# Edge pairs laid along a path of blocks and node tiles, Q made beside the first scores, links moved to GpSimd

## The diff under test

The pairs now lie along a path: each pair goes one block or one node tile further than the one before, so that there are always 196 + 25 - 1 = 220, and a pair never needs a node tile above its own number. The arithmetic for the list gets shorter by five small DVE operations. The selection is multiplied with the tables behind tile 22 of the K and V projections and before Q, and the event `tables` comes then. Only five Q tiles are made before the loop (`Q_FIRST`). The other 20 are made inside it: two a pair beside pairs 0 to 4, one a pair beside pairs 5 to 14 (`q_tiles_at`, `pieces_beside`). The x tiles lie at other places of `ring`, where no gather comes before their Q is done. `breaks` moves on DVE ahead of the loop. `links` moves to POOL, between the fourth gathered quad and the fifth. ACT zeroes `acc` in five parts between its last Q pieces. The table rows go to HBM ahead of the last store of K and V. The first part of x is four tiles in two DMAs, not three in one, and Wq comes in two DMAs.

```diff
-assert -(-E // BLK) + NODE_TILES - 1 <= PAIRS and ET * P >= E
+
+
+assert -(-E // BLK) + NODE_TILES - 1 == PAIRS and E % BLK and ET * P >= E
...
-CNT_AT, DIAG_AT = 15, 21
-SEL_AT, DST_AT = 2, 8
+CNT_AT, DIAG_AT, SEL_AT, TABS_AT = 15, 21, 23, 24
+Q_FIRST, Q_TWICE = 5, 5
 REL_AT = 4
 BRK_AT = 4
-X_PARTS = ((0, 3), (3, 12), (12, 25))
-X_RUN = 3
+X_PARTS = ((0, 4), (4, 12), (12, 25))
+X_RUN = 2
...
-            return bank[2 + t % 4][:, 0:D]
+            return bank[3 + t % 3][:, 0:D]
+
+        def q_tiles_at(p):
+
+            if p < Q_TWICE:
+                return range(Q_FIRST + 2 * p, Q_FIRST + 2 * p + 2)
+            return range(min(NODE_TILES, Q_FIRST + Q_TWICE + p), min(NODE_TILES, Q_FIRST + Q_TWICE + p + 1))
...
+        X_UNITS = [place(g) + 1 for g in range(DEPTH, DEPTH + 12)]
+
         def x_tile(t):
-            lane, run, u = t // (4 * X_RUN), t % (4 * X_RUN) // X_RUN, t % X_RUN
-            return ring[:, lane, (STRIDE * run + 2 + u) * D:(STRIDE * run + 3 + u) * D]
+            return x_run(t - t % X_RUN)[:, t % X_RUN, :]
         def x_run(t):
-            n = min(X_RUN, NODE_TILES - t)
-            lane, run = t // (4 * X_RUN), t % (4 * X_RUN) // X_RUN
-            return ring[:, lane, (STRIDE * run + 2) * D:(STRIDE * run + 2 + n) * D].rearrange("p (t c) -> p t c", c=D)
-
-        assert [place(g) for g in range(DEPTH)] == [STRIDE * g for g in range(DEPTH)] and STRIDE == X_RUN + 2
-        w_q = ring[:, 2, 3 * D:5 * D].rearrange("p (k n) -> p k n", k=KC)
+            if t + 1 == NODE_TILES:
+                return x_end
+            unit = X_UNITS[t // X_RUN]
+            return ring[:, 0:2, unit * D:(unit + 1) * D]
...
+        x_end = carve(wv_flat, D).rearrange("p (t c) -> p t c", t=1)
+        w_q = [a[:, :, :].rearrange("p i c -> p (i c)") for a in (ends2, wgt)]
...
-            for g in range(DEPTH):
+
+            def links():
+                event("ends").wait(pool)
+                pool.memset(hop_f[:, :, STEPS:], 0.0)
+                pool.memset(link_f[:, :, STEPS:], 0.0)
+                pool.memset(link_f[:, 0, 0:1], 0.0)
+                c(pool.memset(link_f[:, 1, STEPS - 1:STEPS], 0.0))
+                c(pool.tensor_copy(link_f[:, 1, 0:STEPS - 1], link_f[:, 0, 1:STEPS]))
+                c(pool.tensor_tensor(hop_f[:, 1, 0:STEPS], hop_f[:, 0, 0:STEPS], link_f[:, 1, 0:STEPS], ALU.mult))
+                c(pool.tensor_tensor(hop_f[:, 0, 0:STEPS], hop_f[:, 0, 0:STEPS], link_f[:, 0, 0:STEPS], ALU.mult))
+                c(pool.tensor_scalar(hop[:, :, :], hop_f[:, :, :], -1.0, BIG, ALU.add, ALU.mult))
+                c(pool.tensor_scalar(link_f[:, :, :], link_f[:, :, :], -1.0, BIG, ALU.add, ALU.mult))
+
+                for i in range(2):
+                    c(pool.tensor_scalar(link[:, i, :], link_f[:, i, :], odd_row[:, i + 1:i + 2], None, ALU.add))
+                event("diffs").set(pool)
+
+            for g in range(DEPTH - 1):
                 gather(g)
+            pool.wait_ge(s_pe, 4)
+            gather(DEPTH - 1)
+            links()
...
+            n_j, c_j, inc, exc, a_j = (rowm[:, i, 0:NODE_TILES] for i in range(2, 7))
+            c(v.tensor_copy(rowi[:, 0, :], bank[6][:, 0:NT]))
+            c(v.tensor_scalar(rowi[:, 1, :], rowi[:, 0, :], BLK.bit_length() - 1, None, ALU.arith_shift_right))
+            c(v.tensor_copy(rowm[:, 0, :], rowi[:, 1, :]))
+            lo, hi = rowm[:, 0, 0:NODE_TILES], rowm[:, 0, 1:NT]
+            c(v.scalar_tensor_tensor(out=c_j, in0=hi, scalar=1.0, in1=lo, op0=ALU.add, op1=ALU.subtract))
             c(v.memset(n_j, 1.0))
...
-            pieces_of_q(0, SEL_AT)
+            c(v.tensor_reduce(odd_row[:, 0:1], ident[:, 1::CS], AX.X, ALU.add))
+            c(v.tensor_scalar(odd_row[:, 1:2], odd_row[:, 0:1], -3.0 * BIG, None, ALU.mult))
+            c(v.tensor_scalar(odd_row[:, 2:3], odd_row[:, 0:1], -1.0, 3.0 * BIG, ALU.add, ALU.mult))
...
+            v.wait_ge(s_pe, 4)
             c(v.scalar_tensor_tensor(out=dloc[:, :], in0=rows[:, 1, :], scalar=-float(P), in1=bank[7][:, 0:STEPS], op0=ALU.mult, op1=ALU.add))
+            event("dloc").set(v)
...
+            v.wait_ge(s_pe, 5)
+            c(v.tensor_copy(rowst[:, :, :, :], bank[2].bitcast(BF16)[0:PP, :].rearrange("p (i q c) -> p i q c", i=2, q=4)))
+            event("rowst").set(v)
...
-            pieces_of_q(SEL_AT, DST_AT)
-
-            v.wait_ge(s_pe, 4)
-            c(v.tensor_copy(rowst[:, :, :, :], bank[7].bitcast(BF16)[0:PP, :].rearrange("p (i q c) -> p i q c", i=2, q=4)))
-            event("rowst").set(v)
-            v.wait_ge(s_pe, 5)
+            v.wait_ge(s_pe, 6)
...
-            pieces_of_q(DST_AT, NODE_TILES + 1)
-
-            def breaks():
...
+            v.tensor_tensor(link_f[:, 0, 1:STEPS], d_first[:, 1:STEPS], hop_f[:, 1, 0:STEPS - 1], ALU.is_equal)
+            c(v.tensor_tensor(hop_f[:, 0, 0:STEPS], d_first, hop_f[:, 1, 0:STEPS], ALU.is_equal))
+            event("ends").set(v)
...
+            def pieces_beside(p):
+                for t in q_tiles_at(p - 2) if p > 1 else (Q_FIRST - 1,) if p else ():
+                    low_piece(t)
+                for t in q_tiles_at(p - 1) if p else ():
+                    rest_of_q(t)
+
             tiles = []
+            pieces_of_q(0, Q_FIRST)
...
+                pieces_beside(4 * o)
...
-                if o == 0:
-                    breaks()
-                if o == 1:
-                    links()
...
+                if t + 1 == NODE_TILES:
+                    event("rowst").wait(sp)
+                    for i, table in enumerate((t_rows, d_rows)):
+                        sp.dma_start(table.rearrange("(q p) c -> p q c", p=PP), rowst[:, i, :, :]).then_inc(s_rows, 16)
                 s_kv.wait(sp, t)
                 sp.dma_start(kv_table[t * P:(t + 1) * P, :], kvq[:, t % NS, :]).then_inc(s_kst[t % NS], 16)
-            event("rowst").wait(sp)
-            for i, table in enumerate((t_rows, d_rows)):
-                sp.dma_start(table.rearrange("(q p) c -> p q c", p=PP), rowst[:, i, :, :]).then_inc(s_rows, 16)
...
-            act.dma_start(w_q, A["Wq"].rearrange("(c p) n -> p c n", p=P)).then_inc(s_w, 16)
+            for k in range(KC):
+                act.dma_start(w_q[k], A["Wq"][k * P:(k + 1) * P, :]).then_inc(s_w, 16)
...
+                if i == NODE_TILES - 5:
+                    event("diffs").wait(act)
+                k = i - (NODE_TILES - 5)
+                if 0 <= k < 5:
+                    ins = act.activation(acc_flat[:, k * ZEROED:(k + 1) * ZEROED], ones[:, 0:1].to_broadcast([P, ZEROED]), ACT.Copy, scale=0.0)
+            ins.then_inc(s_act, 1)
+            act.wait_ge(s_act, 4)
+            event("acc_0").set(act)
...
-                s_rest.wait(pe, t - 4)
+                s_rest.wait(pe, t - 3)
...
-            projections(DIAG_AT, NODE_TILES)
-            event("bq").wait(pe)
-            s_ev.wait(pe, NODE_TILES - 1)
-            queries_of_nodes(0, SEL_AT)
+            projections(DIAG_AT, SEL_AT)
             event("sel").wait(pe)
-            for i in (1, 0):
-                if i == 0:
-                    event("pairs").wait(pe)
+            event("pairs").wait(pe)
+            for i in range(2):
                 for q in range(EQ):
                     ins = pe.matmul(bank[6 + i][:, 0:STEPS], tab_f[:, i, q, :], sel[:, q, :], start=(q == 0), stop=(q == EQ - 1))
-            ins.then_inc(s_pe, 1)
-            queries_of_nodes(SEL_AT, DST_AT)
-
-            event("dval").wait(pe)
-            tabs = bank[7].bitcast(BF16)[0:PP, :].rearrange("p (i q c) -> p i q c", i=2, q=4)
+                ins.then_inc(s_pe, 1)
+            projections(SEL_AT, TABS_AT)
+
+            event("dloc").wait(pe)
+            tabs = bank[2].bitcast(BF16)[0:PP, :].rearrange("p (i q c) -> p i q c", i=2, q=4)
             for i, a in enumerate((typ, dloc)):
                 for q in range(4):
                     ins = pe.transpose(tabs[:, i, q, :], a[:, q * PP:(q + 1) * PP], identb[:, :])
             ins.then_inc(s_pe, 1)
+            projections(TABS_AT, NODE_TILES)
...
+            s_ev.wait(pe, NODE_TILES - 1)
+            queries_of_nodes(0, Q_FIRST)
...
+                s_lo.wait(pe, min(p, NODE_TILES - 1))
...
-            s_lo.wait(pe, NODE_TILES - 1)
             q_tiles = []
+            event("ends").wait(pe)
+            relations(0)
             for p in range(AHEAD):
                 queries(p)
-            relations(0)
             for o in range(LAST_OCT):
                 for i in range(4):
+                    for t in q_tiles_at(4 * o + i):
+                        project_q(t)
```

77 lines of the change are left out of this document (29 added, 48 removed).

## What the kernel has to compute

```python
Q, K, V = (enh @ Wq + bq, enh @ Wk + bk, enh @ Wv + bv)      # (N, 4 heads, 64)
mod_k  = K[src] + 0.2 * rel_w[edge_type][:, None, :]
scores = einsum('ehd,ehd->eh', Q[dst], mod_k) / 8
w      = softmax of scores over the edges of each dst
agg    = segment_sum(w[:, :, None] * V[src], dst)
x = x + layernorm(where(deg > 0, agg, V) @ Wo + bo + node)   # times gamma, plus beta
x = x + top-2-of-16 experts (silu(h @ w1) * (h @ w2)) @ w3, h = layernorm(x)
```

## The kernel as it stood

| | |
|---|---|
| three runs, median | 1204.67 us |
| the profiled execution, its own time | 1205.16 us |
| its span | 1203.4 us |
| busy: PE / DVE / ACT / POOL | 83% / 75% / 55% / 66% |
| mean granted clock of PE | 0.917 |

### One profiled run, no edit

How to read it: one execution, slowest core, us unless ns; L and a number is a source line. 1 busy time by engine, 2 the same in 40 slices (tenths; PEclk the granted TensorE clock), 3 DMA queues, 4 the chain that set the end, 5 groups by cost and what they waited for, 6 DMA issues and landing times.

```text
span 1203.4 us, 23280 instructions
## 1 busy us (share of the span) xinstructions
PE 999.0 (83%) x6966; PEld 811.4 (67%) x6967; DVE 902.2 (75%) x1785; ACT 659.8 (55%) x2356; POOL 792.5 (66%) x766
## 2 busy tenths in 40 slices
PE   5998467877878788788778789935999999999995
PEld 2455345665666566567656566725999999889995
DVE  5855998999999999999999988995444343434442
ACT  3834138988988998889898755752111111111110
POOL 3642577777777777777777285603777876767883
PEclk9999679989998998899899989756999999999998
DMA  6334678888888888888888630264444536544331
GB/s 200 132 106 147 197 233 272 249 258 257 262 264 262 262 260 262 260 266 258 256 253 268 219 111 10 93 231 135 104 93 103 124 75 193 133 110 105 52 52 23
DMA packets 114955, 215.20 MB, mean 179 GB/s; under 512 B 21371, under 2 KB 59179, under 8 KB 114859
## 3 DMA queue, kind: packets, MB, share of 16 engines
q0 software_dynamic: 49536, 132.19, 39.3%
q1 hardware_dynamic: 63659, 80.57, 20.8%
q10 hardware_dynamic: 1664, 1.31, 0.4%
HBM read 191.47 MB, written 22.54 MB: 178 GB/s over the span
## 4 chain that ended last, share of the span: by engine, by line
PE 38%; DVE 21%; issue 15%; POOL 14%; DMA 6%; ACT 3%; DVEq 1%; SPq 1%; POOLq 0%; PEldq 0%; ACTq 0%
PE qe_ps L1803 13%; POOL ring L589 10%; PE bank L1812 8%; DVE ring L851 5%; PE bank L1803 4%; DMA ring<-kv_table,src_idx 3%; DVE ring L845 2%; DVE acc L863 2%; POOL ring L603 2%; ACT wv L1406 2%; PE qe_ps L1629 2%; PE qe_ps L1729 1%; DMA out<-y_st,slot_i 1%; PE qe_ps L1559 1%; PE bank L1559 1%
## 5 line engine op out<-in xcount | busy, mean ns | idle before, releaser
L589 POOL DMA_INDIRECT ring<-kv_table,src_idx x440 | 425.6, 967 | 175.1 <-issue 126.8
L1406 ACT ACTIVATE wv<-ring,wgt 128x64 f32<-128x64 f32 x1628 | 406.4, 340 | 1.7 <-PE qe_ps L1669 0.8
L1629 PE MATMUL qe_ps<-q,hot_t 128*128 x1320 | 206.8, 298 | 119.7 <-DVE ring L851 115.3
L1629 PEld LDWEIGHTS qe_ps<-q,hot_t 128*128 128x128 bf16 x1320 | 125.8, 105 | 171.8 <-issue 148.1
L1528 ACT ACTIVATE act<-qe_ps 128x512 f32<-128x512 f32 x64 | 38.2, 597 | 300.4 <-PE bank L1803 151.6
L1803 PEld LDWEIGHTS qe_ps<-xg_t,ring 128*128 128x128 f32 x1536 | 183.7, 194 | 7.2 <-issue 3.0
L1803 PE MATMUL qe_ps<-xg_t,ring 128*128 128x128 f32 x1536 | 184.2, 277 | 3.4 <-DVEq L100 2.6
L1669 PE MATMUL bank<-wv,hotf 128*128 128x260 f32 x588 | 164.0, 408 | 6.2 <-DVE acc L863 6.2
L643 POOL DMA_INDIRECT out<-y_st,slot_i x64 | 112.1, 1752 | 62.2 <-DMA out<-y_st,slot_i 31.3
L851 DVE TENSOR_TENSOR ring<-ring,qe_ps 128x512 f32<-128x512 f32 x220 | 149.3, 681 | 0.1
L845 DVE TENSOR_TENSOR ring<-ring,bank 128x1024 f32<-128x1024 f32 x110 | 133.9, 1217 | 12.1 <-DMA ring<-kv_table,src_idx 7.4
(11 more groups left out here) (323 smaller groups left out, 1546.0 us busy)
## 6 DMA issues: line engine op xcount, KB each, us to landing
ring<-in_w SPq DMA_DIRECT2D x48, 512.0 KB, 5.1
d_row<-d_rows SPq DMA_DIRECT2D x55, 256.0 KB, 5.4
t_row<-t_rows SPq DMA_DIRECT2D x55, 256.0 KB
ring<-kv_table,src_idx POOLq DMA_INDIRECT x440, 4.3
kv_table<-ring SPq DMA_DIRECT2D x25, 256.0 KB, 2.0
out<-acc SPq DMA_DIRECT2D x26, 128.0 KB, 1.7
x_table<-ring SPq DMA_DIRECT2D x26, 128.0 KB, 1.8
ring<-in_x SPq DMA_DIRECT2D x8, 384.0 KB, 10.1
```

Source lines behind the costliest of these rows:

```text
L589: pool.indirect_dma_start(ring[:, u, place(g) * D:(place(g) + 2) * D], None, kv_table, bass.IndirectOffsetOnAxis(ap=src_idx[:, 4 * g + u:4 ...
L1406: ins = act.activation(wv[:, g % WV_N, u, h, 0:HD], v_rows(g)[:, u, h * HD:(h + 1) * HD], ACT.Copy, scale=w[:, col:col + 1])
L1629: ins = pe.matmul(q_ps[p % AHEAD][:, u * D:(u + 1) * D], hot_t[:, p // 4 % HB_N, hot_cols(p, u)], tile_of(q3, q_tiles[p % 4])[:, k * D:(k ...
```

## On the chip

Run time went down by 1.5%.

The changed kernel takes 1187.11 us in the median of four runs (1185.83 to 1188.13), the kernel before, on the same chip, 1203.95 us in the median of four: ratio 0.9854, 95% interval 0.9834 to 0.9874. Faster, as forecast, but by 17 us (1.5%) instead of 23. The profiled execution took 1188.13 us with a span of 1186.4 us, so 17.0 us less than the one of before.

A forecast was written before the change was run, and what follows sets the result against it. Two engines full at once in the edge loop: DVE and POOL's chain of gathers. Terms -2.2 - 30.3 + 9.5 = -23.0 us take 1205.16 to 1182.2, median 1182; forecast 1178 to 1186 (0.62), range 1176 to 1193.

The forecast's parts named there:

- Step 1: First projections: PE's 2.15 us wait for tile 3's norm goes, -2.2 us for PE from there; ends 0 and -4.
- Step 2: Path arithmetic: ten small DVE operations become five, 3 us less, but hidden ahead of PE's diag product.
- Step 3: Tables and gather start: gathers start at 79.3, 2.2 us earlier than 81.47; ends -4.5 and +2.
- Step 4: Wait for the loop's start: first add_relation at about 89.5 instead of 119.84, POOL's three waits go, -30.3 us.
- Step 5: links on POOL: eleven instructions stand bare in the chain of gathers, +9.5 us; ends 6.5 and 16.5.
- step 6: DVE's own account in the loop: quad 12 due at 157.5 against 182.64, -25.1 us.
- My two roads: Loop's early part: DVE's quad 12 gives -25.1, POOL's gather 33 gives -22.9; the later of the two decides.
- step 7: Costed at nothing: Q tiles on PE beside the loop, ACT's pieces and zeroing, the x tiles' places.
- Rival A: links on POOL is dear (-16.0, 1189) or holds up DVE (-17.5, 1187); written as 1188, chance 0.20.
- B: More is gained: links 6.5 us, gathers start 4.5 earlier, DVE's 27.7 is the limit; -27, 1178, chance 0.09.
- C: PE at its lower clock level paces the first octs: slower by 36 us against the 23, 1218, chance 0.03.
- D: Gathers land late behind loads of one-hot rows, loop starts at 105; about -5, 1200, chance 0.04.

The follow-up runs named there:

- the four edits together: Changed kernel with x in 7 transfers, small tables' transfers behind last store, break rows in oct 0, link's last two operations on ScalarE: 1191.74 us.

## Afterwards

### Why the prediction was right, and where it was off

- *The mechanism* (the end hangs on when the unbroken stretch of gathers begins, and the waits of 30.3 us ahead of it go): right. GpSimd waited 0.3 us for scores. The 17.8 us at gather 33 are at the last gather as 18.3. The run with Q ahead shows that this term is Q's place. As two terms, though, -30.3 and +9.5 don't stand by themselves: with the links out, 9.1 us of waits for scores were there again. The links filled waits that Q's new place alone would have left, so both terms are too large and it is their sum that holds.
- *Step 1, the first projections, -2.2 us*: failed. The wait for tile 3's norm went, but three others took its place (1.80, 1.65 and 2.06 us), and the product on the path started at 62.05, where it had been at 62.12. That the new front comes later by as much as the wait stood only as an end of the range; x in 13 transfers instead of 9 is the likely reason. The first part of x landed at 7.03 instead of 5.46, the second at 14.16 instead of 11.86. With 7 transfers the same product comes 3.1 us earlier in one profile and 2.2 by the medians; 9 transfers of the changed kernel's parts weren't tried.
- *Step 2, the path arithmetic*: hidden, as said. VectorE was ready 4.04 us ahead of the product that it waited for.
- *Step 3, tables and gather start*: first gather at 82.45 instead of 79.3. Most of this is step 1's again: with x in 7 transfers it is 79.35 in one profile, and by the medians of the profiles with 7 and with 13 it comes 2.2 us earlier. The bound that I feared, the small tables' rows ahead of the last store, costs nothing that shows (3.09 and 3.12 us of wait for the landing with them ahead, 3.0 to 3.2 with them behind). The landing took 1 us more than the 2.0 of the earlier trace rows, and I had some 1.1 us for other steps in hand.
- *Step 4, the loop's start*: first `add_relation` at 94.87 instead of 89.5. 3.2 us are the front; the other 2.2 are VectorE's waits for ScalarE's pieces of Q 3 and 4 (0.65 and 1.57 us), which the step had left out. Quad 0 was reduced at 103.2, not 97, just as the 16th gather ended (103.27), so nothing was left of the 2.5 us of room that the step counted on. No wait came of it, since the links lie behind gather 16 and gave this quad and the next ones time; with the links out the waits for scores were back.
- *Step 5, the links, +9.5 us*: between gather 16's end and gather 17 lie 9.52 us, so the size was right. Its parts weren't quite. The two-input operations took 1.17 us for 440 elements, 2.7 ns an element, less than the 3.7 that I took; the one-input ones of 896 elements 0.94 and 0.98 us, 1.1 ns an element; and the last two, of 448 elements, 1.6 us each, 3.5 ns. By the Trainium skill, "GPSIMD Engine Reference", section 3.1, the first two kinds would be an estimated 0.95 and 0.77 us, each short by the same 0.2 us; the last two lie far above its rate for one input, and they are most of what the prediction's 6.5 us by that page lacked. (With the fixed parts of 2.4 us of step 5 the page's figures give an estimated 7.0, not 6.5.)
- *Step 5's part of the sum* was right only because step 6 had VectorE so close behind. My two roads ended 2.2 us apart, -22.9 by GpSimd and -25.1 by VectorE. Without the links, which shortened the chain by 7.5 us, the last gather came 2.5 us earlier.
- *Step 6, VectorE's account*: quad 12 at 164.80 instead of 157.5. From quad 4 to 12 it took 40.4 us, as forecast (8 x 5.05), so all 7.3 us lie ahead of quad 4, which started at 124.4 instead of 117.1. 5.4 are step 4's later start. In octs 0 and 1 some 2.6 us of stalls beside the links (below) and 2.5 us of waits for ScalarE's pieces of Q came on top, which I had at nothing in step 7; of these 5.1 us 1.1 were taken up, since the 115 at the end of oct 1 was some 1.8 us more than the step's own terms add up to (89.5 + 2 x 7.8 + 3.7 + 4.4 = 113.2). And the 2.1 us of wait for quad 4's gather that I had foreseen weren't needed. Gather 33 came 5.1 us after its forecast: 3.2 from the front, and 1.9 since the first 32 gathers took 20.8 and 21.5 us for 16, where I had 20.2 (in the two other profiles the second 16 took 20.5).
- *Rival A* was right in kind and small in size. VectorE's subtractions with both inputs in SBUF took 1.93 and 2.17 us for two while the links ran, and 0.75 for two after them. Subtractions with one input in PSUM took 0.74 for two in the same microseconds. By the Trainium skill, "SBUF — State Buffer", section "Who interferes with whom", the first kind contends with a GpSimd instruction that reads SBUF, and a VectorE instruction with at most one SBUF input, outside the two-port modes, doesn't; the rows agree. *B* didn't come. *C*: TensorE's granted clock was 0.84 from 80 to 113 us, between 1.2 and 2.4 GHz, and under the 0.9 that I had named as a sign; but TensorE's own waits there were for VectorE (2.5, 2.3 and 1.8 us), and VectorE's for TensorE 1.3 us, 0.5 of it in the loop, so it paced little. *D*: the second quad landed in time for VectorE here; with x in 7 transfers in the four edits together VectorE waited 3.6 us for it.
- *The sum*: -23.0 forecast, -17.0 measured. The 6.0 us: 4.6 at the last gather (3.2 the front, 1.9 the gathers' own pace up to gather 33, less 0.5 after it), and 1.3 behind the loop. These are readings of one profile. The step that was mis-sized most is the first.

### What to carry to other kernels

Where two engines are full in the same stretch, a term that falls on one of them isn't worth its own length: work out both accounts to the same point, and what you take off one is worth only the gap to the other. Test it by loading each and by relieving each. Here relieving either gave little, and loading VectorE cost its full length; loading GpSimd wasn't tried. And count the transfers of a load, not only its bytes: with x in 13 transfers instead of 7 the first gather came 2 to 3 us later. And before reading a difference of a few us from one profile, look how much the same mark varies between profiles of one kernel.

### What the runs showed of the hardware that I had not expected

- Twelve transfers of 256 KB held SP's queue for 9.29 us, six of 512 KB for 6.62 us. With the last tile's transfer behind them it was 10.37 and 9.30 us, and 8.31 for the nine transfers of the kernel before, so this time doesn't follow the number alone. Four tiles in one transfer were there at 5.3 to 5.4, in two at 6.0 to 7.0 us.
- GpSimd operations on one input and two constants ran at 1.1 ns an element for 896 elements; with a value per partition and 448 elements, beside a busy VectorE, at 3.5 ns (3.15 us for two; 2.93 to 3.24 us in the eight profiles that have them). Whether the operand or the shared port makes them slow wasn't tried alone.
- The part behind the loop took 519 to 528 us in profiles of kernels that are the same there. A change of 2 or 3 us in the loop can't be told from the median of four runs, nor from the last gather of one profile (652.7 to 657.8 us in three of the changed kernel). From gather 1 to 65 the same kernel stayed within 1.2 us, and there such a change shows.
